# Message kernel of a graph network: GpSimd takes one of eight product sums per chunk in the edge stages

**Profiler page.** How to read it: one execution, slowest core, us unless ns; L and a number is a source line. 1 busy time by engine, 2 the same in 40 slices (tenths; PEclk the granted TensorE clock), 3 DMA queues, 4 the chain that set the end, 5 groups by cost and what they waited for, 6 DMA issues and landing times.

```text
span 20079.6 us, 448007 instructions
## 1 busy us (share of the span) xinstructions
PE 10832.0 (54%) x126768; PEld 7596.1 (38%) x126768; DVE 14912.6 (74%) x22546; ACT 4484.6 (22%) x15807; POOL 10330.4 (51%) x11351
## 2 busy tenths in 40 slices
PE   1634454444546666645644655577774777763224
PEld 1533344444434444445533555333333333332113
DVE  3846676776756666689967988899998899995007
ACT  0000000000014444433312332133331333322331
POOL 0026777777765555547721774155550455532771
PEclk9867888878765555578856887688885788875555
DMA  8001111111113332323342333322223222233344
GB/s 328 18 14 30 32 30 33 30 32 30 30 54 95 95 95 95 95 79 118 118 95 72 118 117 117 94 106 102 106 106 100 92 104 103 105 107 101 141 141 109
DMA packets 1540031, 1802.64 MB, mean 90 GB/s; under 512 B 1066442, under 2 KB 1250554, under 8 KB 1462394
## 3 DMA queue, kind: packets, MB, share of 16 engines
q1 hardware_dynamic: 1218394, 1339.64, 21.2%
q0 software_dynamic: 293936, 297.88, 4.7%
q10 hardware_dynamic: 27120, 157.58, 1.9%
HBM read 1135.91 MB, written 658.41 MB: 89 GB/s over the span
## 4 chain that ended last, share of the span: by engine, by line
issue 29%; POOL 28%; DVE 18%; PE 13%; DMA 4%; ACTq 3%; ACT 2%; DVEq 2%; SPq 0%; POOLq 0%
POOL rec_rows L582 13%; POOL msg_rows L582 12%; PE psW L1238 4%; ACTq L751 3%; DVE NORM L1876 3%; DVE hots L1903 3%; PE psW L1124 2%; PE psW L1139 2%; DMA hots<-msg_rows 2%; PE psM L1279 2%; DVE TA L1869 2%; DVE AR L1740 1%; POOL parts L667 1%; PE psM L1231 1%; PE psT L1120 1%
## 5 line engine op out<-in xcount | busy, mean ns | idle before, releaser
L582 POOL DMA_INDIRECT msg_rows<-parts,DPX x4800 | 4661.8, 971 | 2291.9 <-issue 1393.8
L582 POOL DMA_INDIRECT rec_rows<-big,PUT x3224 | 3183.7, 987 | 1046.8 <-issue 978.6
L1238 PE MATMUL psW<-FW,hids 64*128 64x512 f32 x7680 | 2656.8, 770 | 719.0 <-DVE NORM L1876 600.8
L1903 DVE TENSOR_TENSOR hots<-COL1B,KD 128x2048 bf16<-128x2048 bf16 x1200 | 1429.7, 1219 | 1519.5 <-ACT KD L941 1435.3
L1869 DVE TENSOR_REDUCE TA<-NORM 128x64 f32<-128x1088 f32 x1440 | 1836.0, 1275 | 0.0
L1876 DVE TENSOR_TENSOR NORM<-psW,AR 128x1024 f32<-128x1024 f32 x1440 | 1736.2, 1214 | 54.0 <-PE psW L1238 32.4
L1212 PE MATMUL psW<-TA,hots 128*128 128x128 bf16 x11520 | 976.5, 253 | 1107.7 <-ACT TA L818 1036.7
L582 POOL DMA_INDIRECT key_rows<-keys,DPX x960 | 957.0, 997 | 1184.4 <-ACT keys L771 945.0
L1279 PE MATMUL psM<-hots 128*128 128x48 bf16 x19200 | 957.3, 213 | 1105.9 <-DVE big L1891 504.9
L667 POOL TENSOR_TENSOR parts<-TB,parts 128x512 bf16<-128x512 f32 x480 | 559.2, 1165 | 1926.2 <-ACT parts L829 1921.3
L1848 DVE TENSOR_TENSOR hids<-psW,TB 128x512 f32<-128x512 f32 x1920 | 1302.9, 682 | 259.8 <-PE psW L1212 225.2
(11 more groups left out here) (400 smaller groups left out, 25643.6 us busy)
## 6 DMA issues: line engine op xcount, KB each, us to landing
hots<-hot_rows SPq DMA_DIRECT2D x600, 1024.0 KB
hots<-msg_rows SPq DMA_DIRECT2D x600, 384.0 KB, 3.2
hot_rows<-hots SPq DMA_DIRECT2D x240, 512.0 KB, 4.1
hids<-hid_rows SPq DMA_DIRECT2D x240, 512.0 KB
msg_rows<-parts,DPX POOLq DMA_INDIRECT x4800
rec_rows<-TB ACTq DMA_DIRECT2D x4, 16800.0 KB, 102.4
TB<-rec_rows SPq DMA_DIRECT2D x240, 280.0 KB, 3.1
hid_rows<-hids SPq DMA_DIRECT2D x240, 256.0 KB, 2.1
```

The lines of the kernel that those rows point to most:

```text
L582: return nc.gpsimd.indirect_dma_start(out=rows[:, :], out_offset=bass.IndirectOffsetOnAxis(ap=idx, axis=0), in_=slot[:, c * w:(c + 1) * w] ...
L1238: last = mm(psW[g % 2][:, b * 512:(b + 1) * 512], HT2[h][rows, g * P:(g + 1) * P], FW2[rows, :], start=True, stop=True)
L1903: v.tensor_tensor(D[s].rearrange("p (c k t) -> p c k t", c=16, t=2), pair_cols(COL1B, 16, P), pair_keys(KD[h][:, s * 16:(s + 1) * 16, :], ...
```

**Starting point.**

| | us |
|---|---|
| median of 3 runs | 20117.51 (20080.78 to 20123.74) |
| profiled execution, its time | 20081.38 |
| profiled execution, its span | 20079.6 |
| VectorE busy | 14912.6 (74%) |
| TensorE matmuls busy | 10832.0 (54%) |
| GpSimd busy | 10330.4 (51%) |
| ScalarE busy | 4484.6 (22%) |

**Computes.**

```python
w = jax.nn.relu(edgefeats @ fnet_w1 + fnet_b1) @ fnet_w2 + fnet_b2
W = w.reshape(-1, nc, nc)                       # nc = 16: one 16x16 matrix per edge
for _ in range(NREPEATS):                       # 2
    xj = hx[edge_src]
    m = jnp.einsum('ei,eio->eo', xj, W)
    agg = jax.ops.segment_sum(m, edge_dst, num_segments=n_nodes)
    agg = agg * inv_deg[:, None]
    hx = _gru_cell(agg, hx, gru_w_ih, gru_w_hh, gru_b_ih, gru_b_hh)
```

**Patch.** The sum of group 3 of each chunk leaves VectorE. GpSimd does it in five additions, which halve the 16 products (8, 4, 2, 1) and add the 17th at the end; it waits for each addition before the next. It does so for the next chunk, after the third scatter of the current one; the first chunk of a stage is done ahead of the loop. The waits of ScalarE are set to the new counts: the fill of `PROD` for group 7, and the high part of the chunk, wait for GpSimd's sum.

```diff
--- before.py
+++ after.py
@@ -335,6 +335,7 @@
         rows_ready, found, found_read, found_free, index_ready = (
             sem(n) for n in ("rows_ready", "found", "found_read", "found_free", "index_ready"))
         w_done, w_read, m_reduced, x_copied = (sem(n) for n in ("w_done", "w_read", "m_reduced", "x_copied"))
+        pool_reduced = sem("pool_reduced")
         part_hi, part_rest, part_mid, rows_made = (sem(n) for n in ("part_hi", "part_rest", "part_mid", "rows_made"))
         dst_hot, dst_summed, sums_kept = sem("dst_hot"), sem("dst_summed"), sem("sums_kept")
         keys_cast, keys_doubled = sem("keys_cast"), sem("keys_doubled")
@@ -349,6 +350,12 @@
         CONV_WEIGHTS = 16 * G * (R + 1)
         N_WEIGHTS = CONV_WEIGHTS + 16 * (1 + 3 + 3 * G + 3 * Q)
         NAMES = ["conv1", "conv2", "edge1", "edge2", "sum3"]
+
+        LENT = 3
+
+        def edge_reduced(n, k, g):
+
+            return (k + (n - 2) * NCH) * (GC - 1) + (2 * NG + g + (g < LENT))
 
         def hold(eng, name, s, value):
 
@@ -666,8 +673,17 @@
                 mp = MP[h].rearrange("p (c a f) -> p c a f", a=3, f=F)
                 nc.gpsimd.tensor_tensor(mp[:, :, 2, :], RES.rearrange("p (c f) -> p c f", f=F), mp[:, :, 1, :], ALU.subtract).then_inc(rows_made, 1)
 
+            def lent_reduce(n, k, h):
+
+                hold(pool, "pool", w_read, k * GC + (LENT + 1 + (n - 2) * NG))
+                prod = PROD[LENT % 4].rearrange("p q o i -> p (q o) i")
+                for w in (8, 4, 2, 1):
+                    pst.do(nc.gpsimd.tensor_tensor(prod[:, :, 0:w], prod[:, :, 0:w], prod[:, :, w:2 * w], ALU.add))
+                nc.gpsimd.tensor_tensor(M16[h][:, LENT * Q * F:(LENT + 1) * Q * F].unsqueeze(2), prod[:, :, 0:1], prod[:, :, F:F + 1],
+                                        ALU.add).then_inc(pool_reduced, 1)
+
             def source_pass(n):
-                def pair(t, first):
+                def pair(t, first, last=False):
                     for h in range(2):
                         k = n * NCH + t * 2 + h
                         if NAMES[n][:4] == "edge":
@@ -678,7 +694,15 @@
                         hold(pool, "pool", rows_made, k + 1)
                         for g in range(GC):
                             scatter(msg_rows, SUB * W3, MP[h], g, DPX[h][:, g:g + 1]).then_inc(msg_put[h], 16)
-                loop_pairs(pool, pair, end=CPAIRS)
+                            if NAMES[n][:4] == "edge" and g == 2 and not (last and h == 1):
+                                lent_reduce(n, t * 2 + h + 1, 1 - h)
+
+                if NAMES[n][:4] == "edge":
+                    lent_reduce(n, 0, 0)
+                    loop_pairs(pool, pair, pst, end=CPAIRS - 1)
+                    pair(CPAIRS - 1, False, last=True)
+                else:
+                    loop_pairs(pool, pair, end=CPAIRS)
 
             for n in range(len(NAMES)):
                 source_pass(n)
@@ -819,7 +843,11 @@
 
             def part_high(n, k, h):
 
-                hold(act, "act", m_reduced, (k + 1) * GC + n * NG)
+                if NAMES[n][:4] == "edge":
+                    hold(act, "act", m_reduced, edge_reduced(n, k, GC - 1))
+                    hold(act, "act", pool_reduced, k + (1 + (n - 2) * NCH))
+                else:
+                    hold(act, "act", m_reduced, (k + 1) * GC + n * NG)
                 nc.scalar.copy(MP[h].rearrange("p (c a k) -> p c a k", a=3, k=F)[:, :, 0, :],
                                M16[h].rearrange("p (c k) -> p c k", k=F)).then_inc(part_hi, 1)
 
@@ -864,7 +892,12 @@
                     hold(act, "act", found, k * GC + (g + 1 + n * NG))
                     if not (start and g < 4):
                         hold(act, "act", w_read, k * GC + (g - 3 + (n - 2) * NG))
-                    hold(act, "act", m_reduced, k * GC + (g - 3 + n * NG))
+                    if g < 4:
+                        hold(act, "act", m_reduced, edge_reduced(n, k - 1, g + 4))
+                    elif g - 4 == LENT:
+                        hold(act, "act", pool_reduced, k + (1 + (n - 2) * NCH))
+                    else:
+                        hold(act, "act", m_reduced, edge_reduced(n, k, g - 4))
                     bank = psM[:, g % 2 * 512:g % 2 * 512 + 128].rearrange("p (q k) -> p q k", q=Q)
                     nc.scalar.copy(XS[g % 4].rearrange("p (q k) -> p q k", q=Q), bank[:, :, 0:F])
                     nc.scalar.copy(PROD[g % 4][:, :, :, F], bank[:, :, F:2 * F]).then_inc(x_copied, 1)
@@ -1875,7 +1908,7 @@
                             xs = XS[g % 4].rearrange("p (q i) -> p q i", q=Q).unsqueeze(2).to_broadcast([P, Q, F, F])
                             v.tensor_tensor(PROD[g % 4][:, :, :, 0:F], psW[g % 2][:, :].rearrange("p (q o i) -> p q o i", q=Q, o=F),
                                             xs, ALU.mult).then_inc(w_read, 1)
-                            if g > 0:
+                            if g > 0 and g - 1 != LENT:
                                 reduce(g - 1)
                         reduce(GC - 1)
 
```

**After the run.** Change in run time: +4.5%.

The kernel became slower: 21008.49 us (median of four executions, 21001.35 to 21012.94) against 20114.53 us (four, 20080.78 to 20123.74), a ratio of 1.0447 with a 95% interval of 1.0429 to 1.0465. That is 894 us, or 3.7 us for each of the 240 chunks.

The account below looks back on a forecast made before the run. The prediction took VectorE to bound the two edge stages (busy 2360.26 of 2403 us in the first). Growth of 3.2 us on average over 240 chunks adds about 760 us to 20114.53, giving 20880 us, range 20450 to 21250.

Parts of the forecast that it names:

- VectorE is freed of 1.19 us per chunk at most, 286 us in all: Edge stages: taking one sum in eight from VectorE removes at most 240 x 1.19 = 286 us.
- The sum takes 3.4 us and ends near 14019.9, past the point where its buffer is needed: GpSimd's five adds after the third scatter: some 3.4 us with waits; group 7's multiply starts near 14020.4, not 14017.7.
- The greater cost stands behind ScalarE: the block read and TensorE's restart: Chunk end: block numbers are read only after group 7's fill; row copies move from 14018.29 to about 14023.1, TensorE to 14024.4.
- GpSimd's later scatters: Chunk end on GpSimd: they run into the next chunk but end about when its split needs it; no size given.
- 3.2 us per chunk on average, 760 us in all: Edge stages: average growth of a chunk, adding about 760 us over 240 chunks.
- its two ranges: Growth per chunk: 3 to 4 us as in the chunk shown, about 2 to 2.5 where scatters start about 1.4 us earlier.
- The rival: Third scatter and adds end before ScalarE needs the buffer; 1.19 us kept whole, about 19840 us; chance of faster 0.11.

**Why the prediction was right, and which term was too small.**

The main cause of the slowdown: GpSimd's sum of group 3 ended after ScalarE needed its product buffer for group 7, and since ScalarE runs in order, the fill, the reading of the next chunk's block numbers, its row copies and TensorE's next matrices all stood behind that sum. With a product buffer of its own for group 3, and GpSimd's work left as and where it was, the kernel took 20062.7 us against 20071.23 for the kernel before on that chip, a ratio of 0.9995 (0.9985 to 1.0005), where the change as given has 1.0447.

**VectorE is freed of 1.19 us per chunk at most, 286 us in all.** It was freed of that: its sums are 240 fewer at 1276 ns. None of it reached the end, as VectorE then waited 1176.5 us ahead of its multiplies, where it had waited 54.0. With the extra buffer, which took the stall away, it did not show in the time either (ratio 0.9995).

**The sum takes 3.4 us and ends near 14019.9, past the point where its buffer is needed.** From the third scatter's end to the sum's end it was 3.59 us (14020.98 to 14024.57 in the chunk shown). Interpolating between an operation of 512 elements and one of 4 was good enough; the first add took 1334 ns where 1165 were used, the second 757 where the straight line gives about 700. GpSimd's adds in 13500 to 14500 us of the changed kernel:

```profile
L681 POOL TENSOR_TENSOR TYPB<-TYPB 128x512 f32<-128x512 f32 x44 | 58.7, 1334 | 1.0
...
L681 POOL TENSOR_TENSOR TYPB<-TYPB 128x256 f32<-128x256 f32 x44 | 33.3, 757 | 3.4
L681 POOL TENSOR_TENSOR TYPB<-TYPB 128x128 f32<-128x128 f32 x44 | 20.3, 462 | 3.5
L682 POOL TENSOR_TENSOR TA<-TYPB 128x64 f32<-128x64 f32 x44 | 16.1, 365 | 3.4
L681 POOL TENSOR_TENSOR TYPB<-TYPB 128x64 f32<-128x64 f32 x44 | 14.5, 329 | 3.5
```

The means add up to 3.25 us, for a sum that VectorE does in 1.28. The Trainium skill, GPSIMD Engine Reference, section 4.1 (Engine selection), names VectorE's `tensor_reduce` as the choice for a sum along the free dimension. The trace agrees, with 3.25 against 1.28 us; yet that price was not what made the kernel slower. With the sum of another group put into GpSimd's idle stretch between the two splits, the kernel took 19846.84 us, 1.1% less than the 20071.23 us of the kernel before on that chip.

**The greater cost stands behind ScalarE: the block read and TensorE's restart.** That held. From the end of GpSimd's sum to the next chunk's first multiply the prediction's times allow 5.7 to 6.6 us; on average it was 6.5. ScalarE waited for GpSimd's sum, then for its block numbers, and TensorE and VectorE behind it (waits of the changed kernel in 13500 to 14500 us, 44 chunks: total, times, longest):

```profile
ACT AR L902 <- POOL TA L682: 246.0, 44, 7.9
DVE NORM L1909 <- PE psW L1271: 146.0, 88, 2.6
...
DVE TYPB L1909 <- ACT TYPB L903: 74.8, 44, 3.7
```

Per chunk, VectorE waits 3.3 us for TensorE and 1.7 us for the fill. Reading the block numbers of every second chunk ahead of the fill took about 250 us off (a ratio to the kernel before of 1.0322 in place of 1.0447). GpSimd's later scatters were not late, as forecast: after the last of them it still waited 2.0 us per chunk for ScalarE, ahead of the next chunk's first split (87.9 us in these 44 chunks).

**3.2 us per chunk on average, 760 us in all.** This term was too small: it was 3.7 us and 894 us. The middles of its two ranges, 3 to 4 us and 2 to 2.5 us, give only 2.9, so a part of what it lacked was already made up by rounding upwards. The step that failed was that half of the chunks would grow by only 2 to 2.5 us because their scatters start 1.4 us earlier. Before, there were two kinds of chunk, mostly in turn; in the chunks shown GpSimd's last split, ahead of the scatters, came 17.24 and 20.29 us apart (timeline before, then after):

```profile
14011.00 1.16 POOL L667 TENSOR_TENSOR parts<-TB,parts 128x512 bf16<-128x512 f32 x1 [5.04 <-ACT parts L829]
14028.24 1.16 POOL L667 TENSOR_TENSOR parts<-TB,parts 128x512 bf16<-128x512 f32 x1 [3.56 <-ACT parts L829]
14048.53 1.16 POOL L667 TENSOR_TENSOR parts<-TB,parts 128x512 bf16<-128x512 f32 x1 [5.04 <-ACT parts L829]
```

```profile
14015.49 1.16 POOL L674 TENSOR_TENSOR parts<-TB,parts 128x512 bf16<-128x512 f32 x1 [4.26 <-ACT parts L857]
14038.46 1.16 POOL L674 TENSOR_TENSOR parts<-TB,parts 128x512 bf16<-128x512 f32 x1 [4.84 <-ACT parts L857]
14060.82 1.16 POOL L674 TENSOR_TENSOR parts<-TB,parts 128x512 bf16<-128x512 f32 x1 [3.63 <-ACT parts L857]
```

Now it comes 22.97 and 22.36 us apart. Counted in both traces over 228 of the 240 chunks (without those at the ends of the two stages), the time from a chunk's first multiply to this split was 5.85 us in 139 chunks and 7.26 in 89 before; now it is 6.34 us in 99 and 7.26 in 129. So early chunks are left, but they are fewer and half a microsecond less early, and the mean moved from 6.40 to 6.87 us, which the prediction had put at nothing. Chunks now take 22.2 us where the split is early and 22.9 where it is late, against 18.8 on average before: they grew by about 3.4 and 4.1 us, not by 2 to 2.5 and 3 to 4.

TensorE's clock goes with this, though no run tested it apart. The first four matmuls of a chunk that make matrices took 2.08 us in all 228 chunks, where before they did so in 139; the next four took 2.08 us in each of the 129 late chunks and at most 1.75 in the early ones. TensorE idled 6.68 us ahead of the chunk of 14005.6 and 6.25 us ahead of that of 14028, and ran at the lower of its two levels, 1.2 GHz, when it started again (windows view of the changed kernel; the number after GpSimd's count is the granted clock):

```profile
14005.60:14010.90 5.30, 5.25 (x44) 2.17 (x44) 1.49 (x3) 1.60 (x7) 2.70 (x3) 0.50 0.08 28
14010.90:14018.40 7.50, 6.08 (x70) 2.76 (x66) 7.50 (x7) 2.40 (x12) 2.43 (x3) 1.00 0.00 0
```

In the first stretch the four matmuls of a group took 2.08 us, in the second 1.13 us. The Trainium skill, TensorE: Matmul & The Clock Gate, Part 1, says that the array's clock falls to the half rate when it has been idle and comes back when it is busy; the trace agrees, with 0.50 behind an idle stretch of 6.68 us and 1.00 later in the same chunk.

**The rival: the sum ends in time and the 1.19 us are kept.** Not here, but it is right about what decides. On the chip where the changed kernel would take about 20968 us, it took 20462.61 us with the sum moved ahead by two scatters, and 19846.84 us with the sum moved into the idle stretch, for a group whose product is ready then. The rival named about 19840 us; that the two times nearly meet is partly luck, as the kernel before was 43 us faster on that chip. The gain was 224 of the 286 us. And a sum that nobody waits for is not enough: with the extra buffer, group 3's sum gained nothing.

**GpSimd's load or contention as the cause.** Refuted by the run with a fifth product buffer, which has the same adds beside the same multiplies and took 20062.7 us against 20071.23. In the changed kernel a multiply of VectorE took 1218 ns instead of 1214, a sum 1276 instead of 1275.

**What to carry to other kernels.**

Before work moves to an engine that is half idle, follow its result: find the first instruction that will wait for it, and everything that stands behind that instruction on its in-order engine, and place the work so that it ends ahead of that. A buffer that is used again in the same round turns a late helper into a stall of the whole loop; one buffer more, or a group whose product is ready when the helper idles, takes the stall away. Once the full engine is relieved, look for what comes next: with the extra buffer alone its 1.19 us per chunk went into a wait for TensorE, while a sum taken out earlier in the chunk and put into the helper's idle stretch gained 224 us.

**What was unexpected of the hardware.**

TensorE's restart stands in the delay: behind idle stretches of 6.25 and 6.68 us the first groups of a chunk ran at the granted clock 0.50, with 2.08 us for four matmuls that take 1.13 us at 1.00. In the kernel before, a chunk's first four took 2.08 us as well in 139 of 228 chunks; now they do in all. What this alone costs the kernel was not tried.

GpSimd's first halving add took 1334 ns, where its splits of the same 512 elements take 1152 and 1158 ns in the same stretch. The add reads and writes runs of 8 elements in place with a gap after each, beside VectorE's work; which of these costs the 0.18 us was not tried.
